# Attention and mixture-of-experts layer: the band's zero column left out, and the maxima's rows issued at another place

**Trace summary.** The page is one execution under the profiler, slowest core; times in us unless marked ns, Lnnn a source line. Parts: engine busy times, 40 slices in busy tenths (PEclk is TensorE's granted clock), DMA queues, the critical chain, the costliest instruction groups (busy, mean ns, idle before and its releaser), DMA issues.

```text
span 2193.7 us, 46361 instructions
## 1 busy us (share of the span) xinstructions
PE 1850.4 (84%) x13796; PEld 1176.0 (54%) x13797; DVE 1598.2 (73%) x5890; ACT 909.2 (41%) x1958; POOL 719.7 (33%) x1043
## 2 busy tenths in 40 slices
PE   4517899999999999998999989899998588888765
PEld 2303555555555555555555555555555466666554
DVE  6887888788887888887788888788874233333777
ACT  2202444444444444444444444444445233333333
POOL 2201222223222233222223322222332444443776
PEclk8657999999999999999999999899999799999999
DMA  9948899888988988897898988789881655556887
GB/s 312 333 111 214 223 245 234 235 234 232 243 232 226 247 235 248 226 241 208 221 246 241 244 227 232 207 231 251 232 218 39 211 153 166 165 152 158 240 253 217
DMA packets 504263, 481.72 MB, mean 220 GB/s; under 512 B 42146, under 2 KB 473586, under 8 KB 504066
## 3 DMA queue, kind: packets, MB, share of 16 engines
q1 hardware_dynamic: 447938, 408.02, 67.7%
q0 software_dynamic: 28448, 44.76, 7.9%
q10 hardware_dynamic: 27680, 26.52, 3.9%
HBM read 278.64 MB, written 199.89 MB: 218 GB/s over the span
## 4 chain that ended last, share of the span: by engine, by line
PE 48%; DVE 20%; DMA 12%; issue 12%; POOL 6%; SPq 1%; ACT 1%; DVEq 0%; POOLq 0%; ACTq 0%
PE bank L775 9%; PE bank L747 7%; PE bank L801 7%; DMA kept<-mrow 7%; PE bank L951 6%; DVE dump L1379 5%; PE bank L751 4%; PE bank L962 3%; DMA arena<-expert_out,idx 3%; DVE mrest L1378 3%; PE bank L824 2%; DVE columns L1400 2%; DVE bias_sb L1391 2%; PE bank L943 2%; PE bank L750 2%
## 5 line engine op out<-in xcount | busy, mean ns | idle before, releaser
L1114 ACT ACTIVATE kept<-bank 128x512 f32<-128x512 f32 x1024 | 607.1, 597 | 809.2 <-PE bank L751 797.4
L1378 DVE TENSOR_REDUCE mrest<-bank 128x1 f32<-128x256 f32 x1024 | 431.0, 421 | 193.2 <-PE bank L775 130.7
L1379 DVE CUSTOM_DVE_ANT_0 dump<-bank,arena 128x256 bf16<-128x256 f32 x1024 | 424.8, 415 | 0.0
L775 PE MATMUL bank<-kept 96*128 96x128 bf16 (+4 forms) x3072 | 372.7, 264 | 12.5 <-DVE mwin L1379 11.8
L747 PE MATMUL bank<-ident,arena 128*128 128x128 f32 x1536 | 354.0, 285 | 0.9 <-ACT kept L1114 0.9
L1391 DVE SCALAR_TENSOR_TENSOR bias_sb<-tri,bank 128x129 f32<-128x129 f32 x1024 | 286.1, 348 | 60.1 <-PE bank L790 58.9
L603 POOL TENSOR_TENSOR parts<-columns,parts 128x512 bf16<-128x512 f32 x96 | 111.5, 1162 | 628.5 <-DVE parts L1402 628.2
L747 PEld LDWEIGHTS bank<-ident,arena 128*128 128x128 f32 x1536 | 193.5, 142 | 205.4 <-issue 110.5
L775 PEld LDWEIGHTS bank<-kept 96*128 96x128 bf16 (+1 forms) x3072 | 196.8, 102 | 180.0 <-issue 116.4
L750 PE MATMUL bank<-kept 98*128 98x64 bf16 (+3 forms) x1024 | 282.2, 276 | 0.0
L751 PE MATMUL bank<-kept 98*128 98x448 bf16 (+3 forms) x1024 | 281.8, 275 | 0.0
(11 more groups left out here) (148 smaller groups left out, 2662.5 us busy)
## 6 DMA issues: line engine op xcount, KB each, us to landing
arena<-bias_rows SPq DMA_DIRECT2D x128, 768.0 KB, 9.1
kept<-qk_parts SPq DMA_DIRECT2D x192, 384.0 KB, 7.7
bias_rows<-bias_sb SPq DMA_DIRECT2D x128, 516.0 KB
qk_parts<-parts SPq DMA_DIRECT2D x96, 384.0 KB
qk_parts<-parts SPq DMA_DIRECT2D x96, 256.0 KB
expert_out<-arena SPq DMA_DIRECT2D x144, 128.0 KB
arena<-bias_rows SPq DMA_DIRECT2D x256, 64.0 KB, 8.8
qk_parts<-parts SPq DMA_DIRECT2D x96, 128.0 KB
```

The costliest lines, as they stand in the source:

```text
L775: mm = pe.matmul(bank[to, c0:c0 + m], q[:, h, rows], k[:, X, h, j0:j0 + m], start=True, stop=True)
L1114: a.activation(probs[:, J % 2, h], ST[un % 2][:, :], ACT.Exp).then_inc(S("exp_done"), 1)
L1378: v.tensor_reduce(mrest[:, un:un + 1], FB[un % 3][:, EPITCH:L], AX.X, ALU.max)
L1379: v.tensor_tensor_reduce(dump[:, un % 2, 0:EPITCH], FB[un % 3][:, 0:EPITCH], win[:, s.p1q, window_at(un), 0:EPITCH], 1.0, -3.4028234663852 ...
```

**Starting point.**

| | before |
|---|---|
| median of three runs | 2186.51 us |
| the profiled execution's own time / its span | 2195.46 / 2193.7 us |
| TensorE busy, its granted clock | 1850.4 us (84%), 0.95 |
| VectorE busy | 1598.2 us (73%) |
| GpSimd busy | 719.7 us (33%) |
| one element of the chain of waits, DMA `kept<-mrow` | 7% of the span |

**Reference program.**

```python
rel = jnp.clip(pos[None, :] - pos[:, None], -K, K) + K      # K = 64
bias_r = jnp.einsum('bhid,rd->bhir', qh, rel_pe)            # 2K + 1 = 129 rows in rel_pe
bias = jnp.take_along_axis(bias_r, rel, axis=-1)
attn = jax.nn.softmax(scores + bias, axis=-1)
...
xn = _layernorm(x); g = _silu(_L0_ffn_ref(xn, ...)); x = x + attention(xn) * g
```

**Change tried.** The band loses its column 128, which `tri` makes zero: 128 columns are computed, evicted and stored, column 128 of the rows in memory keeps the zeros written there at the start. Four tiles of 128 columns fill a bank, so the 16 tiles of a step form four groups, in units 11 to 14, where there were seven groups of 3, 3, 2, 2, 2, 2, 2 tiles in units 11 to 15. On GpSimd the four DMAs of the maxima come before the subtraction of array 1 (of 0, 1, 2), where they came before that of array 2, and in step 1 before all four stores of the attention's output, where they came after two of them.

```diff
-        bias_sb = sb("bias_sb", [P, 2, HI // 2, NREL], F32)
+        bias_sb = sb("bias_sb", [P, 2, HI // 2, P], F32)
-        tri = sb("tri", [P, NREL], F32)
+        tri = sb("tri", [P, P], F32)
-        rel_ops = sb("rel_ops", [KROWS, NREL], BF16)
+        rel_ops = sb("rel_ops", [KROWS, P], BF16)
...
-        E_AT = spread([1, 1, 2, 2, 1], 11)
-        E_SIZES = [3, 3, 2, 2, 2, 2, 2]
+        E_AT = spread([1, 1, 1, 1], 11)
+        E_SIZES = [4, 4, 4, 4]
...
-                        sp.dma_start(bias_d[s.p0q % 2, hs].rearrange("h p c -> p h c")[:, :, 0:NREL],
+                        sp.dma_start(bias_d[s.p0q % 2, hs].rearrange("h p c -> p h c")[:, :, 0:P],
...
             def emit(s):
                 if s.proj:
                     for c in range(3):
-                        if c == 2 and s.p1:
+                        if c == 1 and s.p1:
                             store_maxima(s)
                         split_low(s, c)
                 spread_rows(s)
-                if s.oproj:
-                    store_attention(s, (2, 3))
                 if s.p1 and not s.proj:
                     store_maxima(s)
                 if s.oproj:
-                    store_attention(s, (4, 5))
+                    store_attention(s, (2, 3, 4, 5))
...
-                        mm = pe.matmul(bank[to, c * NREL:(c + 1) * NREL], q[:, h * L + rows.start:h * L + rows.stop],
+                        mm = pe.matmul(bank[to, c * P:(c + 1) * P], q[:, h * L + rows.start:h * L + rows.stop],
...
-                    e = FB[(FILL_E + g) % 3][:, c * NREL:(c + 1) * NREL]
+                    e = FB[(FILL_E + g) % 3][:, c * P:(c + 1) * P]
```

More of the change, by code:

```diff
@@ L139, in build @@
         relp = sb("relp", [HD, 3, NREL], BF16)
-        rel_ops = sb("rel_ops", [KROWS, NREL], BF16)
+        rel_ops = sb("rel_ops", [KROWS, P], BF16)
+        assert NREL == P + 1
         dump = sb("dump", [P, 2, 2 * P], BF16)
@@ L256, in build @@
         FILLS = FILL_E + len(E_SIZES)
-        assert FILLS % 3 == 0 and E_ENDS[-1] == HI and max(E_SIZES) * NREL <= 512
+        assert FILLS % 3 == 0 and E_ENDS[-1] == HI and max(E_SIZES) * P <= 512
         PV_LAST_AT, OT_AT, TURN_AT, NORM_AT = 1, 2, 4, 5
@@ L458, in after @@
                             g = g0 + k * step
-                            sp.dma_start(rel_ops[g * HD:(g + 1) * HD, :], relp[:, part, :]).then_inc(S("rel_in"), 16)
+                            sp.dma_start(rel_ops[g * HD:(g + 1) * HD, :], relp[:, part, 0:P]).then_inc(S("rel_in"), 16)
                 if 0 <= n - ZERO_AT < len(BIAS_RUNS):
@@ L589, in _ @@
             g.affine_select(out=tri[:], in_=tri[:], compare_op=ALU.is_ge, fill=0.0, base=P - 1,
-                            pattern=[[-1, NREL]], channel_multiplier=-1).then_inc(S("tri_done"), 1)
+                            pattern=[[-1, P]], channel_multiplier=-1).then_inc(S("tri_done"), 1)
             g.memset(zeros, 0.0).then_inc(S("zeros_done"), 1)
```

**Predicted.** It took a step's end to be bound by the chain of waits from last maximum over cast and DMA issues to the next scores. 72 plus 18 gave 90 us, half expected, 45 us: 2141 us, range 2108 to 2170 us.

**After the run.** Slower: a run takes 1.8% more time than it did.

The change made the kernel slower: 2226.73 us, the median of four runs (2221.09 to 2228.51), against 2184.12 us of the kernel before on the same chip; the ratio is 1.0181, with a 95% interval of 1.0157 to 1.0205. The profiled execution's span is 2225.7 us, its granted clock 0.932 against 0.950.

A forecast was written before the change was run, and what follows sets the result against it.

The forecast's parts named there:

- With the subtraction moved behind them they can go at once: GpSimd in projecting steps: maxima's rows, issued 3.4 and 1.4 us after the cast, could go at once.
- The strongest way to the other side: Later subtraction and output stores hold back the band's stores in SyncE's queue: 2202 us; slower by over 0.3% 0.07.
- The 72 us for the projecting steps: GpSimd's delay between cast and issue of the maxima's rows: mean 2.4 us over 30 steps, 72 us at most.
- The 18 us for the steps that store the attention's output: Two stores of together 1.19 us ahead of the maxima, 15 times: 18 us.
- The cap from the waits: Savings capped by TensorE's waits over the steps' 1490 us: 45 us for the rows, 48 us for VectorE emptying banks.
- then only arrives earlier at the first wait: Larger groups remove most of TensorE's bank waits, but it just reaches the wait for the maxima's rows sooner.
- The missing column at some 3 us, and the shorter DMA rows at hardly more: Band: under 1% of its matmuls and evictions, some 3 us; shorter DMA rows worth hardly more.
- The two moves did need each other: Step's end: larger groups only bring TensorE earlier to the rows' wait, so groups and earlier rows need each other.

**Why the prediction was wrong.**

The forecast was 2141 us with a range of 2108 to 2170 us; the kernel took 2226.73 us. Ratios below are to the kernel before on the same chip.

**The main cause.** GpSimd's subtraction of array 1, moved behind the four DMA issues of the maxima, came to run beside VectorE's subtraction of array 2. That instruction took 1.91 us instead of 0.69 us in 27 of 30 projecting steps, 32.8 us in all. VectorE emptied the band's banks later by that, and TensorE had, in the step shown, a second pause of 0.87 us behind its pause of 1.35 us for the maxima's rows. In 27 of the 31 odd steps, of which all but the last follow a projecting one, the first weighted sums then ran wholly or in part at 1.2 GHz instead of 2.4, where it had been 5. With only the overlap taken away, by one wait of GpSimd, the changed kernel went from 1.0181 to 0.9964 of the kernel before, with 9 such starts; GpSimd's part of the change alone went from 1.0230 to 0.9963 by the same wait. Between the first and the last cast of the maxima, TensorE was at 1.2 GHz for 65 us before, for 145 us after the change and for 68 us without the overlap (one profiled execution of each). By estimate at most half of the 77 us, 38 us, is what the clock took of the 48 us between 1.0181 and 0.9964.

**The step that failed first: "With the subtraction moved behind them they can go at once", as a gain without a price.** The prediction moved an instruction and did not look at what it would then stand beside. The timelines had it. GpSimd's subtraction takes 1.16 us and started 2.9 us after the cast of the maxima had ended (0.6 us to the first issue, 2.3 us for the issues). At that distance behind the cast VectorE of before was just going from the subtraction of array 2 to the cast behind it, within its own memory, where GpSimd's subtractions had stood over evictions from TensorE's banks. The strongest way to the other side was thought of as late stores held in queues; with the order changed and the collision gone, those stores cost nothing that shows (0.9963).

Of this the Trainium skill says, in "SBUF — State Buffer", section "SBUF: two separate sides", that VectorE and GpSimd share one pair of memory ports as an exclusive lock, which binds a VectorE instruction with two inputs in that memory (against a GpSimd operation that reads it) or in a two-port mode, and that the loser blocks fully. The traces agree in the size: the subtraction has two such inputs and ended 0.56 us after GpSimd's in all 27 cases, and evictions with one input in a bank were not lengthened. The cast, which grew too, has one input in that memory; whether it ran in a two-port mode no run here shows. The same section says that whoever starts first keeps the pair. Here the trace differs: VectorE's record starts 0.16 to 0.21 us before GpSimd's, and it was VectorE that was long, while GpSimd's took its usual 1.16 us. The measurement decides, with the reserve that a record's start need not be the moment of the lock.

**The 72 us for the projecting steps.** They were the mean of two gaps between the cast and the issue, 3.4 and 1.4 us, over 30 steps. The gap of 3.4 us is a rarity, found in one projecting step of the trace (3.41 us) and, as 3.86 us, in one step that stores the attention's output. It was not the subtraction's either: GpSimd stood idle for 1.95 us of it, waiting for nothing that the profile shows, and with the subtraction moved 3.17 us were left at the same two steps. The typical gap is 1.41 us, and it shrank to 0.62 us, by 0.8 us. And in the typical projecting step before, TensorE, still busy with the band, reached the next step's first product at nearly the moment at which the rows landed: it began 0.2 us after the last scores had begun, without a recorded pause, and 0.17 us after them when the rows came earlier. Earlier rows had hardly anything to shorten there. With GpSimd's part alone and no collision TensorE's wait for the rows fell from 36.3 to 27.4 us over 1200 us, and the kernel gained 0.4%, 8 us. A chain of waits through one unusual step was read as that of all.

**The 18 us for the steps that store the attention's output.** The two stores ahead of the maxima's rows were priced at their own 1.19 us in 15 steps. The gap between the cast and the issue shrank from 1.28 to 0.64 us there, which is 10 us at most, and it is contained in the 0.4% just named.

**The cap from the waits** summed TensorE's waits for the rows (45 us) and for the banks (48 us) as time to be had. The second kind fell as forecast, from 39.0 us to nothing at the band's matmuls over 1200 us, except for 13.6 us that came back at the next step's scores. But these waits stood between matmuls at the end of a step, split it into pieces of 0.7 and 0.9 us, and kept TensorE at work until the rows came. With four groups the band was done in unit 14. In the band's part of the change alone the waits were joined to one pause of 1.7 us or more ahead of the next step, 27 odd steps began at the low clock, and TensorE was at 1.2 GHz for 130 us between the first and the last cast of the maxima, against 37 us with the columns alone. The prediction said that TensorE "then only arrives earlier at the first wait", which is right, and priced that at zero. The grouping measured 1.6% on the wrong side, from 0.9911 with the columns alone to 1.0066 with the groups added. With the pause filled by 14 thrown-away transposes the same kernel took 0.9958, with 44 us at 1.2 GHz. So 1.1% of the 1.6% is the idle pause and the clock behind it, and not banks handed back late, for that run left the groups as they were; what the other 0.5% is stays open.

**The missing column at some 3 us, and the shorter DMA rows at hardly more.** The columns alone, 128 of them in the seven groups of before, measured 0.9%, 19 us below 2187.61 us by the ratio. The matmuls and evictions gave what was said: 286.1 us of evictions became 284.6 us and 131.4 us of matmuls 130.5 us. The rest is put down to the DMA rows, which no run changed alone. The traces show a packet of 516 bytes at 35.3 ns on average and packets of 512 bytes at 30.8 ns, there are 131,072 of them, and the maxima's rows, whose landing the step behind a non-projecting one waits for, landed sooner: from the last issue to the next step's first product 3.61 us became 3.12 us after step 3 of an item, and 3.14 became 2.32 us after step 1. The Trainium skill has a rule for this in "DMA: Bandwidth & Descriptors", section "How a descriptor splits into AXI transactions": an aligned descriptor is cut into pieces of 256 bytes and a leftover, so 4 bytes over 512 are a third piece. The direction agrees with the 35.3 against 30.8 ns; no run here separates the pieces from the bytes.

**How the parts add up.** Columns 0.9911, groups 1.016, GpSimd's order without collision 0.9963: together 1.003 if they multiplied. Measured without the collision were 0.9964. The earlier rows shorten the very pause that the groups had opened, from some 1.8 to 1.4 us in the middle of the 31 cases, and 9 starts at the low clock are left of 27: with the four groups the earlier rows were worth 1.0% (1.0066 to 0.9964), without them 0.4%. The two moves did need each other, as the prediction had it, but all parts without the collision gave 0.4%, less than the columns alone. The columns with GpSimd's order and its added wait, and without the four groups, were not run; by the product of the two ratios they would come to 0.987, an estimate.

**What to carry to other kernels.**

Before an instruction is moved on one engine, lay its new place over the other engines' timelines: VectorE and GpSimd working within the on-chip memory at once lengthened VectorE's instruction by about the length of GpSimd's, while the same GpSimd instruction beside evictions was free. Several short waits of TensorE that are joined into one pause ahead of a critical stretch can cost more than they save; count what the clock does after the pause, and try work that is thrown away as a test. And take a gap's typical value from many steps before it is multiplied by their number.

**What the runs showed of the hardware.**

- A GpSimd subtraction of 1.16 us kept its length in every run; beside it VectorE's subtraction of 128x512 grew from 0.69 to 1.91 us, its cast of the same size from 0.43 to 1.45 us. GpSimd never was the one that waited. The 147 evictions of the changed kernel that ran beside it kept their 0.35 us.
- What TensorE's clock did after a pause ahead of an odd step depended on what came next. Of the pauses of 1.1 to 1.6 us in the changed kernel without the collision, 2 of 18 were followed by first weighted sums at the low clock; with the collision, which in the step shown set a second pause of 0.87 us behind the first, 15 of 19 were. In the band's part alone the pauses were 1.7 us or more, and 27 of 31 were. The time at the low level was paid by the stretch that follows: 1.91 us for eight matmuls that take 1.05 us.
- Fourteen transposes, 1.5 us, of thrown-away work in pauses of 1.7 us or more were worth 1.1% of the kernel.
- Four bytes fewer in a row, 512 instead of 516, went with 4.5 ns less in the mean packet and with small transfers that share the DMA engines landing 0.5 to 0.8 us sooner.
